# Layer-2 bias of the first two tiles seeded by matmuls, and an earlier place for the first roundings and the second codes, in a recommender kernel on one core

### What does this kernel compute?

```python
user = user_emb[user_id]                       # 125000 x 64 table
face = scale[:, None, :] * tanh(stack([gender_emb[gender], attr_emb[attribute], age_emb[age]]))
so = square(embeddings.sum(1)) - square(embeddings).sum(1)
fm = linear_part + 0.5 * so.sum(1)[:, None]
vis = visual @ visu_w.T + visu_b               # 256 -> 64
x = concatenate([embeddings.reshape(B, 5 * 64), vis], 1)
x = relu(x @ w1.T + b1)
x = relu(x @ w2.T + b2)                        # layer 2, 512 x 512
x = x @ w3.T + b3
return softmax(fm + x, axis=1)
```

### What does the change do?

The bias of layer 2 comes a second time as `bias2`, a row of 2 KB in a zeroed tile `seed_bias`; `seed_ones` is zero but for a first row of ones. Two plain float32 matmuls of 128x128 by 128x512 put the bias into the banks of tiles 0 and 1, in place of five of the eight small matmuls that kept TensorE busy, with one more such behind them. The matmuls of tiles 0 and 1 accumulate on it, and VectorE's two additions go. ScalarE and VectorE round the first visual rows and scales (and VectorE makes the scaled codes) ahead of the first half of the fold. The transfer of the second codes and scales is issued ahead of the four w2 chunks, and their rounding and one-hot rows come earlier. The first user gather has a semaphore of its own, and whoever waits for the first group's users waits for both. Left out are hunks with declarations, and the same edits (start=False, the new waits) where they come again.

```diff
@@ -254,6 +258,14 @@
+        def users_landed(engine, g):
+
+            if g == 0:
+                engine.wait_ge(first_users_in, 16)
+                engine.wait_ge(user_in[0], 16)
+            else:
+                engine.wait_ge(user_in[g], 16 * TILES_PER_GROUP)
+
         def last_half(half):
@@ -277,11 +289,11 @@
             sp.dma_start(vis_in[:, 1], visual[:, 1]).then_inc(visual_in[1], 16)
+            sp.dma_start(lookup_in[:, 1], lookup_inputs[:, 1]).then_inc(lookups_in[1], 16)
             w2_chunk(0)
...
             w2_chunk(3)
-            sp.dma_start(lookup_in[:, 1], lookup_inputs[:, 1]).then_inc(lookups_in[1], 16)
             sp.dma_start(tab[:, 0:2 * EMB + 2], lookup_tables).then_inc(tab_in, 16)
@@ -299,9 +311,10 @@
                         in_offset=bass.IndirectOffsetOnAxis(ap=emb_idx[:, t:t + 1], axis=0),
-                    ).then_inc(user_in[t // TILES_PER_GROUP], 16)
+                    ).then_inc(first_users_in if t == 0 else user_in[t // TILES_PER_GROUP], 16)
...
             nc.gpsimd.memset(fold_bias[:], 0.0).then_inc(bias_zeroed, 1)
+            nc.gpsimd.memset(seed_bias[:], 0.0).then_inc(bias_zeroed, 1)
             pool.wait_ge(emb_idx_ready, 1)
@@ -382,7 +395,7 @@
-                act.wait_ge(user_in[g], 16 * TILES_PER_GROUP)
+                users_landed(act, g)
                 for t in range(g * TILES_PER_GROUP, (g + 1) * TILES_PER_GROUP):
@@ -428,20 +441,23 @@
             nc.scalar.dma_start(fold_bias[LOOKUP:LOOKUP + 1, :], bias1).then_inc(bias_in, 16)
+            act.wait_ge(bias_zeroed, 2)
+            nc.scalar.dma_start(seed_bias[0:1, :], bias2).then_inc(seed_bias_in, 16)
             act.wait_ge(early_in, 16)
...
             nc.scalar.activation(r(visw_hi), visw, ACT.Copy).then_inc(visw_hi_done, 1)
-            fold_half_hi(0)
             visual_hi(0, 0)
             round_scale(0, 0)
+            fold_half_hi(0)
             fold_half_hi(1)
...
             visual_hi(1, 1)
+            round_scale(1, 1)
             first_hi(0)
@@ -451,7 +467,6 @@
-            round_scale(1, 1)
             inputs_hi(1, 1)
@@ -578,9 +593,6 @@
                 rows = ps_l2[tile % 4][:]
-                if tile < ADDED_TILES:
-                    link(nc.vector.tensor_tensor(out=hidden2[:, tile, :], in0=rows, in1=b2_b, op=ALU.add))
-                    rows = hidden2[:, tile, :]
                 for j in range(2):
@@ -599,6 +611,8 @@
             nc.vector.memset(warm[:], 0.0).then_inc(warm_zeroed, 1)
+            link(nc.vector.memset(seed_ones[:], 0.0))
+            nc.vector.memset(seed_ones[0:1, :], 1.0).then_inc(ones_ready, 1)
             dve.wait_ge(ids_in, 16)
@@ -615,10 +629,10 @@
                                     ALU.subtract).then_inc(visw_lo_done, 1)
-            fold_half_lo(0)
             visual_lo(0, 0)
...
             scaled_hot(0, 0)
+            fold_half_lo(0)
             fold_half_lo(1)
@@ -634,8 +648,8 @@
+            make_hots(1, 1)
             plain_hot(0, 0)
-            make_hots(1, 1)
             inputs_lo(1, 1)
@@ -746,7 +760,7 @@
-                pe.wait_ge(user_in[g], 16 * TILES_PER_GROUP)
+                users_landed(pe, g)
                 pe.wait_ge(vis_rest_done, g + 1)
@@ -795,16 +809,15 @@
                 tile = 2 * g + t
-                if tile >= ADDED_TILES:
-                    pe.wait_ge(l2_seeded, tile - ADDED_TILES + 1)
+                if tile >= FIRST_TILES:
+                    pe.wait_ge(l2_seeded, tile - FIRST_TILES + 1)
                 o = ps_l2[tile % 4][:]
...
                     hi = r(h_hi[:, parity, k, tc])
-                    nc.tensor.matmul(o, hi, r(w2_hi[:, k, :]), start=(k == 0 and tile < ADDED_TILES), stop=False,
-                                     skip_group_check=True)
+                    nc.tensor.matmul(o, hi, r(w2_hi[:, k, :]), start=False, stop=False, skip_group_check=True)
                     nc.tensor.matmul(o, hi, r(w2_lo[:, k, :]), start=False, stop=False, skip_group_check=True)
@@ -855,7 +868,13 @@
             keep_warm(1, ps_l2[2][:]).then_inc(fold_marked, 1)
-            keep_warm(8, ps_l2[3][:])
+            keep_warm(3, ps_l2[3][:])
+
+            pe.wait_ge(ones_ready, 1)
+            pe.wait_ge(seed_bias_in, 16)
+            for t in range(FIRST_TILES):
+                nc.tensor.matmul(ps_l2[t][:], seed_ones[:], seed_bias[:], start=True, stop=True)
+            keep_warm(1, ps_l2[3][:])
@@ -866,10 +885,10 @@
                 last.then_inc(fold_done, 1)
-            keep_warm(3, ps_l2[0][:])
+            keep_warm(3, ps_l2[3][:])
             pe.wait_ge(visw_lo_done, 1)
             project(0, 0)
-            keep_warm(2, ps_l2[0][:])
+            keep_warm(2, ps_l2[3][:])
```

More of the change, by code:

```diff
@@ L30 @@
 VISW_COLS = 2 * EMB + 1
-ADDED_TILES = 2
+FIRST_TILES = 2
 def rec_program(nc, visual, user_ids, lookup_inputs, scale_cols, user_emb, fm_user, hidden1_w, fold_w,
-                early_in_dram, visu_w, identity, bias1, lookup_tables, w2, out_rows, out):
+                early_in_dram, visu_w, identity, bias1, bias2, lookup_tables, w2, out_rows, out):
     fp32 = mybir.dt.float32
@@ L82, in rec_program @@
         warm = sb("warm", [P, HIDDEN], bf16)
+        seed_bias = sb("seed_bias", [P, HIDDEN])
+        seed_ones = sb("seed_ones", [P, P])
         visw_both = sb("visw_both", [P, 2, P])
@@ L128, in rec_program @@
         base = sb("base", [P, TILES, 2])
-        hidden2 = sb("hidden2", [P, ADDED_TILES, HIDDEN])
         dot_sink = sb("dot_sink", [P, 4, 2, HIDDEN])
@@ L164, in rec_program @@
         user_in = [sem(f"user_in{g}") for g in range(GROUPS)]
+        first_users_in = sem("first_users_in")
         fm_rows_in = sem("fm_rows_in")
@@ L183, in rec_program @@
         bias_zeroed = sem("bias_zeroed")
+        seed_bias_in = sem("seed_bias_in")
+        ones_ready = sem("ones_ready")
         fold_marked = sem("fold_marked")
@@ L316, in _ @@
             for g in range(GROUPS):
-                pool.wait_ge(user_in[g], 16 * TILES_PER_GROUP)
+                users_landed(pool, g)
             pool.wait_ge(fm_taken, GROUPS - 2)
@@ L821, in first_layer2 @@
                         tc = slice(t * P, (t + 1) * P)
-                        nc.tensor.matmul(ps_l2[t][:], r(h_hi[:, 0, k, tc]), r(w2_hi[:, k, :]), start=(k == 0),
-                                         stop=False)
+                        nc.tensor.matmul(ps_l2[t][:], r(h_hi[:, 0, k, tc]), r(w2_hi[:, k, :]), start=False,
+                                         stop=False, skip_group_check=True)
                         nc.tensor.matmul(ps_l2[t][:], r(h_lo[:, 0, k, tc]), r(w2_hi[:, k, :]), start=False,
-                                         stop=False)
+                                         stop=False, skip_group_check=True)
                 for k in range(KT):
@@ L829, in first_layer2 @@
                         last = nc.tensor.matmul(ps_l2[t][:], r(h_hi[:, 0, k, t * P:(t + 1) * P]), r(w2_lo[:, k, :]),
-                                                start=False, stop=(k == KT - 1))
+                                                start=False, stop=(k == KT - 1), skip_group_check=True)
                         if k == KT - 1:
@@ L836, in last_layer2 @@
             def last_layer2(half):
-                pe.wait_ge(l2_seeded, TILES - ADDED_TILES + half)
+                pe.wait_ge(l2_seeded, TILES - FIRST_TILES + half)
                 hc = slice(half * HALF, (half + 1) * HALF)
@@ L998 @@
         "bias1": np.asarray(L0_rec_b1)[None, :],
+        "bias2": np.asarray(L0_rec_b2)[None, :],
         "lookup_tables": lookup_tables,
```

### Where does the old version spend its time?

One profiled execution on the slowest core, in us unless ns is written; L12 is line 12 of the kernel. 1 busy time (PEld: TensorE's weight loads), 2 busy tenths in 40 slices (PEclk: granted clock), 3 DMA queues, 4 the chain that ended last, 5 costly groups with the idle time before them and its releaser, 6 DMA issues.

```text
span 88.8 us, 1442 instructions
## 1 busy us (share of the span) xinstructions
PE 82.7 (93%) x469; PEld 67.8 (76%) x469; DVE 66.5 (75%) x181; ACT 48.6 (55%) x150; POOL 37.7 (42%) x45
## 2 busy tenths in 40 slices
PE   4999889999999999999999999999999999999910
PEld 1356568778869977997789888988898879888910
DVE  1716958999999999496749864985499969088981
ACT  1617469659792697375646654674477240980210
POOL 3575000877877877778777800000019502021110
PEclk9999999999999999999999999999999999999997
DMA  0999999999999979821011000000000000000000
GB/s 5 273 331 248 308 181 325 397 407 359 192 217 91 58 22 21 21 12 1 1 8 1 1 1 0 0 0 0 7 0 0 0 0 0 0 0 7 0 0 7
DMA packets 5288, 7.78 MB, mean 88 GB/s; under 512 B 1621, under 2 KB 2081, under 8 KB 5282
## 3 DMA queue, kind: packets, MB, share of 16 engines
q1 hardware_dynamic: 4256, 7.15, 23.3%
q0 software_dynamic: 1024, 0.54, 18.8%
q10 hardware_dynamic: 2, 0.00, 0.0%
HBM read 7.68 MB, written 0.02 MB: 87 GB/s over the span
## 4 chain that ended last, share of the span: by engine, by line
PE 67%; DMA 19%; SPq 6%; DVE 2%; issue 2%; POOL 1%; ACT 0%; ACTq 0%; DVEq 0%
PE ps_l L806 13%; PE ps_l L809 13%; PE ps_l L808 13%; DMA w_raw<-w 10%; DMA user_rows<-user_emb,emb_idx 9%; PE ps_h L760 4%; PE ps_h L761 3%; PE ps_h L767 3%; PE ps_h L771 3%; PE ps_h L768 3%; PE ps_xa L743 3%; PE ps_fm L793 2%; PE ps_xa L752 2%; PE ps_fm L792 1%; SPq L270 1%
## 5 line engine op out<-in xcount | busy, mean ns | idle before, releaser
L585 DVE SCALAR_TENSOR_TENSOR dot_sink<-ps_l,out_b 128x512 f32<-128x512 f32 x26 | 16.9, 688 | 9.3 <-PE ps_l L809 9.2
L299 POOL DMA_INDIRECT user_rows<-user_emb,emb_idx x16 | 16.1, 1008 | 13.6 <-DMA w_raw<-w 7.3
L806 PE MATMUL ps_l<-w_hi,h_hi 128*128 128x512 f32 x52 | 21.1, 406 | 0.1
L808 PE MATMUL ps_l<-w_lo,h_hi 128*128 128x512 f32 x52 | 20.5, 395 | 0.0
L809 PE MATMUL ps_l<-w_hi,h_lo 128*128 128x512 f32 x52 | 20.5, 395 | 0.0
L311 POOL DMA_INDIRECT fm_rows<-fm_user,fm_idx x16 | 15.3, 954 | 4.9 <-issue 4.9
L416 ACT ACTIVATE ps_l<-out_b 128x512 f32<-128x512 f32 x15 | 8.9, 596 | 7.2 <-DVE dot_sink L585 7.1
L809 PEld LDWEIGHTS ps_l<-w_hi,h_lo 128*128 128x128 f32 x52 | 9.8, 188 | 2.4
L806 PEld LDWEIGHTS ps_l<-w_hi,h_hi 128*128 128x128 f32 x52 | 9.8, 188 | 2.0 <-issue 0.2
L808 PEld LDWEIGHTS ps_l<-w_lo,h_hi 128*128 128x128 f32 x52 | 9.8, 188 | 1.8
L369 ACT ACTIVATE xa_hi<-ps_xa,visw_in 128x256 fp32r<-128x256 f32 x8 | 3.8, 476 | 11.1 <-PE ps_xa L752 9.0
(11 more groups left out here) (135 smaller groups left out, 174.8 us busy)
## 6 DMA issues: line engine op xcount, KB each, us to landing
vis_in<-visual SPq DMA_DIRECT2D x8, 256.0 KB, 7.3
lookup_in<-lookup_inputs SPq DMA_DIRECT2D x8, 256.0 KB, 8.4
w_raw<-w SPq DMA_DIRECT2D x4, 256.0 KB, 7.4
out_b<-out_rows SPq DMA_DIRECT2D x1, 768.0 KB, 8.1
fold_w_sb<-fold_w SPq DMA_DIRECT2D x1, 512.0 KB, 3.8
user_rows<-user_emb,emb_idx POOLq DMA_INDIRECT x16, 8.5
w_raw<-hidden_w SPq DMA_DIRECT2D x1, 256.0 KB, 5.8
fm_rows<-fm_user,fm_idx POOLq DMA_INDIRECT x16
```

Source lines behind the costliest of these rows:

```text
L299: nc.gpsimd.indirect_dma_start(out=user_rows[:, t, :], out_offset=None, in_=user_emb, in_offset=bass.IndirectOffsetOnAxis(ap=emb_idx[:, t: ...
L585: last = nc.vector.scalar_tensor_tensor(out=dot_sink[:, tile % 4, j, :], in0=rows, scalar=0.0, in1=w3_b[:, j, :], op0=ALU.max, op1=ALU.mul ...
L806: nc.tensor.matmul(o, hi, r(w2_hi[:, k, :]), start=(k == 0 and tile < ADDED_TILES), stop=False, skip_group_check=True)
L808: nc.tensor.matmul(o, hi, r(w2_lo[:, k, :]), start=False, stop=False, skip_group_check=True)
```

### What were the times without the change?

| what | value |
|---|---|
| time, median of 3 runs | 90.64 us (90.48 to 90.70) |
| the profiled execution: its time, its span | 90.93 us, 88.8 us |
| TensorE busy | 82.7 us (93%), granted clock 0.995 |
| VectorE busy | 66.5 us (75%) |
| ScalarE busy | 48.6 us (55%) |
| GpSimd busy | 37.7 us (42%) |
| VectorE's addition of the bias to tile 0 | starts at 21.15 us, takes 0.68 us |
| issue of the second codes and scales | starts at 6.87 us, takes 1.34 us |
| first use of the second scales (ScalarE) | starts at 16.62 us |
| w2 chunk, second codes and scales | 256 KB each |
| busy in the stretch from 30 to 80 us | TensorE 50.00 us, VectorE 37.72 us |

### What happened to the run time?

Change in run time: +2.2%.

The changed kernel took 92.65 us (median of 4 runs, 92.43 to 93.31) against 90.67 us (median of 4, 90.48 to 91.15): a ratio of 1.0222, with a 95% interval of 1.0155 to 1.0289. The profiled execution after took 93.31 us, with a span of 91.2 us; it is the slowest of the four, so its 2.4 us over the span of before overstate the 2.0 us between the medians.

The account below looks back on a forecast made before the run. The prediction took the chain from the last w2 chunk through the held gathers to TensorE's group 2 transposes as the bound. Only the new transfer order counted: 90.64 + 0.45 = 91.1 us, range 90.4 to 91.8.

Parts of the forecast that it names:

- the landing of the first users: First group's transposes on TensorE: start at 11.09 us after an idle 0.30 us; most of a fold delay hidden before then.
- the hold on the later gathers: 256 KB ahead of w2 costs 0.65 to 1.0 us; held gathers issue about 0.8 us later; 0.45 us passed on.
- No gain from VectorE's two additions: VectorE loses two additions of 0.68 us each; TensorE then only waits longer at the transposes of group 2.
- No gain from rounding the first visual rows and scales early: Rounding ahead of the fold is worth nothing, because layer 1 of the first group is held by its users.
- The seeding matmuls: Two matmuls on TensorE, about 1.7 us, replacing filler matmuls; most of a delay of the fold hidden before 11.09 us.
- slow path: At the start on TensorE: seeding at half clock could push the fold past the users' landing; no separate size given.

### Why was the prediction wrong?

The prediction said 91.1 us, 90.4 to 91.8, slower; the measured time was 92.65 us. The direction was right, the size was not, and the main mechanism was another than the one named.

**What failed: the landing of the first users was taken as fixed.** The prediction used the 11.09 us at which TensorE transposes the first users' rows (the gathered rows of the first 256 samples) only as a shelter, behind which a later fold would be hidden. It is the point that sets most of the time. From those transposes on TensorE hardly stops, and in the profiled executions that have no long wait further on and kept their clock the rest of the span is 77.3 to 77.8 us, whatever else was changed. The new order of the transfers moved the point: the last of the first users' rows landed at 11.0 to 11.8 us in the four kernels with w2 first, and at 11.6 to 13.0 us in the six with other data ahead of w2. These are single executions and the two ranges overlap a little, so the case rests on the times. With only the second codes and scales (the codes' part) moved ahead of w2, in transfer and in rounding, the kernel took 92.39 us (1.0153 times before); with all of the change but that part it took 90.95 us (1.0031). With the codes first and the later gathers let go one w2 chunk earlier it took 92.57 us (1.0205), and the same kernel with the first users' rows brought by plain transfers in place of gathers took 90.80 us (0.9957). The later landing of the first users' rows is the main cause of the slower kernel.

**What was mis-sized: the hold on the later gathers, named as the path.** GpSimd holds twelve gathers back until the last w2 chunk has landed, among them the one that TensorE's transposes of group 2 wait for. The prediction let 256 KB make that chunk 0.8 us late and passed 0.45 us of it on to the end. In the profile of the change the gathers were issued 2.8 us later, 1.7 of them because SyncE issued the chunk that much later, which the prediction had not priced, and the gather of group 2 landed 2.3 us later, at 27.28 us. Yet a hold that ends one chunk earlier gained nothing on the kernel before (0.9998) and nothing on the kernel with the codes first (92.57 against 92.39 us, in different sessions). With the codes first and the full hold that gather was issued at 19.18 us but landed at 25.77, only 0.8 us later than before, and TensorE did not wait for it. (Its clock was low in that execution and it came there at 28.93 us; at the pace of the others it would, by an estimate from 13.12 us and the 13.45 us of work given below, have come there at 26.6 us or later, with the rows already there.)

In the full change it does count. TensorE comes to the transposes of group 2 with 0.3 us less work behind the first users' (13.45 us without the wait, 13.78 before), since VectorE's two additions are gone, and then waits 0.91 us for the gather; the shorter hold took the time from 92.65 to 91.70 us, and left the kernel at 1.0128 times before. So up to 0.95 of the 2.0 us can be the hold's, and about 1.0 us stays without any wait there. The division is not settled: the profile with the shorter hold also had the first users 1.15 us earlier, one execution with all of the change but the codes' part waited 0.78 us at the same place, and the full change with its first users on time was not run.

**How the chain misled.** In the profile of before the last wait on the chain was the gather of group 2 at 24.99 us, so the chain led back through the hold. But the wait there was only 0.17 us; with the wait gone, TensorE's own work from the first transposes on is the path. A link with 0.2 us of slack behind it is one of two near-equal paths, and the other has to be costed as well.

**The terms off the path were judged rightly**, but for one size. No gain from VectorE's two additions: the seeding alone, which drops them, gave 1.0029 (0.9985 to 1.0073), and in the full change they came back as a longer wait, as forecast. No gain from rounding the first visual rows and scales early: 1.0031 with it, 1.0029 without. The seeding matmuls were put at 1.7 us and took 2.87 us (3.67 to the next start at 6.54), because TensorE ran at half speed there, as the weight loads of the changed kernel show: the seeding's are 0.85 us apart, where the fold's, whose matmuls have half the columns, are 0.21 us apart a little later (four in 0.84 us, the last taking 0.19), so that 0.43 was to be expected. The rows are start us, us, what:

```profile
4.66 0.34 PEld L876 LDWEIGHTS ps_l<-seed_bias,seed_ones 128*128 128x128 f32 x1 [0.52 <-issue]
5.51 0.34 PEld L876 LDWEIGHTS ps_l<-seed_bias,seed_ones 128*128 128x128 f32 x1 [0.52 <-issue]
...
6.54 0.84 PEld L885 LDWEIGHTS ps_fm<-fold_w_sb,early 128*128 128x128 f32 x4 [0.33 <-issue]
```

The fold came 0.9 us later, but not by the seeding alone: its own weights landed at 6.14 us, where they had landed at 5.45, and with the seeding alone TensorE waited 0.40 us for them. The prediction's slow path, a seeding at half clock that pushes the fold past the landing of the users, did not come about: TensorE still stood idle for 1.15 us ahead of the first users' transposes, so the fold's delay was hidden there, as forecast.

**What stays open** is why other data ahead of w2 delay these gathers. Either way SyncE issues four transfers of 256 KB between about 5 and 7 us, and half of the parts land at 9.7 to 10.4 us with gathers in all ten kernels; it is the last parts that come up to 2 us later. The visual rows of group 2, sent ahead of w2 in place of the codes, cost half as much in the timed runs (1.0076) as the codes (1.0153), so it is not the codes alone, and no run tells whether the place in memory of the data or something else decides. The Trainium skill, page "DMA: Bandwidth & Descriptors", section "Why a DMA increments its semaphore by 16 and not by 1", says that a transfer is spread over up to 16 engines that finish independently, and the semaphore is full only with the last; the landings here agree, with 1.0 to 2.9 us between the middle part and the last. The same page, section "Queues, rings and completion order", says that each of these engines takes turns between its queues a packet at a time, so that a gather shares an engine with the plain transfers in flight; that fits a gather that suffers from what is queued beside it, but no run here shows one engine by itself.

### What carries over to other kernels?

When an engine works without a gap to the end, find where that run of work begins and ask of every edit whether it moves that point; a last wait of 0.2 us further down the chain is a second candidate. The last part of a small gather at the start can move by 1 to 2 us when only the order of the large plain transfers beside it changes (11.0 to 13.0 us here), so such an order is to be costed for the gather as well; plain transfers of the same rows took the loss away here. Where one execution of each kernel leaves two causes that move together, cross the two edits instead of reading the profile harder.

### What did the runs show of the hardware?

An idle time at the start can cost twice. In the profiled execution of the kernel with only the codes' part (94.84 us) TensorE stood idle for 2.53 us ahead of the first transposes, and its clock fell to the lower of its two levels, 1.2 GHz, for some 7 us. First its row in TensorE's timeline, then its windows (length; busy time of TensorE, its weight loads, VectorE, ScalarE, GpSimd; granted clock as a share of full speed; DMA share; GB/s):

```profile
13.12 0.61 PE L752 MATMUL ps_xa<-ident,user_rows 128*64 128x128 f32 x2 [2.53 <-issue]
```

```profile
10.00:12.00 2.00, 0.60 (x5) 0.39 (x4) 0.82 (x2) 0.00 (x0) 0.00 (x0) 1.00 1.03 227
12.00:15.00 3.00, 1.88 (x7) 1.13 (x8) 0.69 (x2) 1.23 (x3) 0.00 (x0) 0.53 1.01 197
15.00:17.00 2.00, 2.00 (x11) 2.00 (x11) 0.91 (x2) 1.33 (x5) 0.00 (x0) 0.50 0.97 346
17.00:20.00 3.00, 3.00 (x13) 2.63 (x12) 2.96 (x6) 2.43 (x6) 2.01 (x2) 0.67 0.96 314
```

The time behind the first transposes was some 2 us longer (79.7 us, where the others have 77.3 to 77.8). After idle times of 1.15 and 1.62 us, in the profiles of the change and of the codes' part with the shorter hold, the column stayed at 1.00. But the length of the idle time alone does not decide it: in the profile with the visual rows first the idle time was 1.69 us, and the clock fell all the same, only after 14 us, when TensorE had been at work again since 12.90, and the rest of the span was 78.9 us:

```profile
12.00:15.00 3.00, 1.87 (x10) 1.43 (x11) 1.14 (x2) 0.99 (x2) 0.00 (x0) 0.88 1.01 184
15.00:17.00 2.00, 2.00 (x12) 2.00 (x11) 1.16 (x4) 1.62 (x4) 0.00 (x0) 0.50 0.97 318
```

In the first 5 us the column reads 1.00 too. Yet in the kernel before the filler matmuls of 512 columns start 0.43 us apart there (nine of them in 4.05 us, the last taking 0.6) and 0.21 us apart from 7.6 us on (three in 0.81 us, the last taking 0.38): at the start of a kernel the spacing of the matmuls tells the speed, not the column.

```profile
1.59 4.05 PE L852 MATMUL ps_l<-warm 128*128 128x512 bf16 x9
...
7.59 0.81 PE L852 MATMUL ps_l<-warm 128*128 128x512 bf16 x3
```
